# Windowed attention on one core: maxima before subtractions, and one sum and one reciprocal for both halves of a step

### Which function is being tuned?

```python
# 64 tokens a window, 8 heads of 16 channels; rope on q and k; windows of the last rows are masked
q = _rope2(q.reshape(-1, WS[0], WS[1], HD)).reshape(B_, HEADS, N, HD)
k = _rope2(k.reshape(-1, WS[0], WS[1], HD)).reshape(B_, HEADS, N, HD)
attn = jnp.einsum('bhnd,bhmd->bhnm', q * SCALE, k)
attn = attn.reshape(Bs, nWm, HEADS, N, N) + mask[None, :, None, :, :]
attn = jax.nn.softmax(attn, axis=-1).reshape(B_, HEADS, N, N)
out = jnp.einsum('bhnm,bhmd->bhnd', attn, v)
...
out = out.reshape(Bs * H * W, C) @ W_proj + b_proj
```

### Which lines change?

On VectorE, a step took maximum, difference, maximum, difference over its two halves. It now takes both maxima and then both differences. The two halves of `prob`, `total` and `inv` share one tile each, and one sum over 128 x 16 x 64 and one reciprocal over 128 x 16 stand where there were two of each; they wait for both exponentials. GpSimd waits for the one reciprocal before the first of its two multiplications. ScalarE and TensorE do what they did, on slices of the joint tile.

```diff
--- before.py
+++ after.py
@@ -315,11 +315,11 @@
         k_r = [sh.sb(ctx, f"at_k{i}", [P, QUAD]) for i in range(2)]
         k_bd = [sh.sb(ctx, f"at_k_bd{i}", [P, HEADS // 2, QUAD]) for i in range(2)]
         v_bd = [sh.sb(ctx, f"at_v_bd{i}", [P, 4, 4, 2 * HD]) for i in range(3)]
-        prob = [[sh.sb(ctx, f"at_prob{i}{p}", [P, HEADS, WIN]) for p in range(2)] for i in range(2)]
+        prob = [sh.sb(ctx, f"at_prob{i}", [P, 2, HEADS, WIN]) for i in range(2)]
         prob_t = [sh.sb(ctx, f"at_prob_t{p}", [P, 4, P]) for p in range(2)]
         top = [sh.sb(ctx, f"at_top{p}", [P, HEADS]) for p in range(2)]
-        total = [sh.sb(ctx, f"at_total{p}", [P, HEADS]) for p in range(2)]
-        inv = [[sh.sb(ctx, f"at_inv{i}{p}", [P, HEADS]) for p in range(2)] for i in range(2)]
+        total = sh.sb(ctx, "at_total", [P, 2, HEADS])
+        inv = [sh.sb(ctx, f"at_inv{i}", [P, 2, HEADS]) for i in range(2)]
 
         o_buf = [sh.sb(ctx, f"at_o{i}", [P, 16 * SIDE]) for i in range(2)]
 
@@ -420,11 +420,11 @@
             def step(n, j, row):
                 i = j % 2
                 rotate_k(n + 2, i)
+                pool.wait_ge(s["inv"], n + 1)
                 for p in range(2):
-                    pool.wait_ge(s["inv"], 2 * n + p + 1)
                     nc.gpsimd.tensor_tensor(
-                        prob[i][p][:, :, :], prob[i][p][:, :, :],
-                        inv[i][p][:, :].unsqueeze(2).broadcast_to([P, HEADS, WIN]),
+                        prob[i][:, p], prob[i][:, p],
+                        inv[i][:, p].unsqueeze(2).broadcast_to([P, HEADS, WIN]),
                         ALU.mult).then_inc(s["normed"], 1)
                 rotate_q(n + 2, i)
 
@@ -487,7 +487,7 @@
             def step(n, j, row):
                 for p in range(2):
                     act.wait_ge(s["shifted"], n * 2 + p + 3)
-                    nc.scalar.activation(prob[j % 2][p][:, :, :], prob[j % 2][p][:, :, :],
+                    nc.scalar.activation(prob[j % 2][:, p], prob[j % 2][:, p],
                                          ACT.Exp).then_inc(s["exped"], 1)
                     if p == 0:
                         if j == 2 and not row.first:
@@ -538,25 +538,25 @@
             def step(n, j, row):
                 i = j % 2
                 dve.wait_ge(s["scores"], n + 1)
+                src = [ps_s[:, :, QUAD * p:QUAD * (p + 1)].rearrange("p b (h m) -> p b h m", m=WIN) for p in range(2)]
+                split = [P, 2, HEADS // 2, WIN]
                 for p in range(2):
-                    src = ps_s[:, :, QUAD * p:QUAD * (p + 1)].rearrange("p b (h m) -> p b h m", m=WIN)
-                    out = prob[i][p][:, :, :].rearrange("p (b h) m -> p b h m", b=2)
-                    split = [P, 2, HEADS // 2, WIN]
+                    nc.vector.reduce_max(top[p][:, :].rearrange("p (b h) -> p b h", b=2), src[p], AX.X)\
+                        .then_inc(s["top"], 1)
+                for p in range(2):
                     dve.wait_ge(s["turned"], n * 2 + p + 1)
-                    nc.vector.reduce_max(top[p][:, :].rearrange("p (b h) -> p b h", b=2), src, AX.X)\
-                        .then_inc(s["top"], 1)
                     dve.wait_ge(s["top"], 2 * n + p + 1)
                     nc.vector.tensor_tensor(
-                        out, src, top[p][:, :].rearrange("p (b h) -> p b h", b=2).unsqueeze(3).broadcast_to(split),
+                        prob[i][:, p].rearrange("p (b h) m -> p b h m", b=2), src[p],
+                        top[p][:, :].rearrange("p (b h) -> p b h", b=2).unsqueeze(3).broadcast_to(split),
                         ALU.subtract).then_inc(s["shifted"], 1)
                 turn_k(n + 2)
                 if j >= 2 and not row.first:
                     add_projection(row, j - 2)
-                for p in range(2):
-                    dve.wait_ge(s["exped"], 2 * n + p + 1)
-                    nc.vector.reduce_sum(total[p][:, :], prob[i][p][:, :, :], AX.X).then_inc(s["summed"], 1)
-                    dve.wait_ge(s["summed"], 2 * n + p + 1)
-                    nc.vector.reciprocal(inv[i][p][:, :], total[p][:, :]).then_inc(s["inv"], 1)
+                dve.wait_ge(s["exped"], 2 * n + 2)
+                nc.vector.reduce_sum(total[:, :, :], prob[i][:, :, :, :], AX.X).then_inc(s["summed"], 1)
+                dve.wait_ge(s["summed"], n + 1)
+                nc.vector.reciprocal(inv[i][:, :, :], total[:, :, :]).then_inc(s["inv"], 1)
 
             def add_projection(row, i):
 
@@ -640,7 +640,7 @@
                     for hp in range(4):
                         last = nc.tensor.transpose(
                             ps_t[p][:, hp * P:(hp + 1) * P],
-                            prob[i][p][:, 2 * hp:2 * hp + 2, :].rearrange("p h m -> p (h m)"),
+                            prob[i][:, p, 2 * hp:2 * hp + 2, :].rearrange("p h m -> p (h m)"),
                             sh.const[:, C_ID:C_ID + P])
                     last.then_inc(s["turned"], 1)
```

### What does the profiler show before the change?

One profiled execution on the slowest core, in us unless ns is written; L12 is line 12 of the kernel. 1 busy time (PEld: TensorE's weight loads), 2 busy tenths in 40 slices (PEclk: granted clock), 3 DMA queues, 4 the chain that ended last, 5 costly groups with the idle time before them and its releaser, 6 DMA issues. The chain is left out here.

```text
span 2215.8 us, 72910 instructions
## 1 busy us (share of the span) xinstructions
PE 1995.7 (90%) x29714; PEld 1085.9 (49%) x29714; DVE 1636.2 (74%) x3427; ACT 1188.7 (54%) x2577; POOL 1055.0 (48%) x1235
## 2 busy tenths in 40 slices
PE   7799999999999999969992698989999989999996
PEld 6466666566666666646661233333444433333332
DVE  8799899989998999843336788886767655556553
ACT  7677777777777777732223454443444433343330
POOL 0688777877787778759203643331122211111100
PEclk9899999999999999989996899999999999999997
DMA  9011111111111111114447867864444434444434
GB/s 358 21 38 52 38 51 39 53 37 52 39 52 38 52 39 52 38 46 105 107 107 258 272 211 227 239 206 119 130 144 129 131 95 126 126 127 130 116 90 111
DMA packets 225594, 243.77 MB, mean 110 GB/s; under 512 B 125680, under 2 KB 192496, under 8 KB 225264
## 3 DMA queue, kind: packets, MB, share of 16 engines
q1 hardware_dynamic: 225264, 239.13, 36.2%
HBM read 92.48 MB, written 89.65 MB: 82 GB/s over the span
## 5 line engine op out<-in xcount | busy, mean ns | idle before, releaser
L1241 POOL TENSOR_SCALAR l_x<-l_x,l_scale,l_shift 128x384 f32<-128x384 f32 x192 | 150.4, 783 | 596.9 <-PE banks L1655 590.4
L425 POOL TENSOR_TENSOR at_prob<-at_prob,at_inv 128x512 f32<-128x512 f32 x288 | 294.2, 1042 | 116.7 <-DVE at_inv L559 111.5
L1613 PE MATMUL banks<-l_a,l_taps 128*32 128x384 f32 x3456 | 313.8, 494 | 19.0 <-ACT l_r L1313 19.0
L1628 PE MATMUL banks<-l_above,l_taps 128*32 128x384 f32 x1728 | 307.3, 489 | 5.8 <-ACT l_above L1328 3.7
L1324 ACT ACTIVATE l_above<-l_below 96x384 f32<-96x384 f32 x144 | 75.5, 524 | 439.6 <-DVE l_below L1499 226.5
L1628 PE MATMUL banks<-l_below,l_taps 128*32 128x384 f32 x1728 | 306.1, 489 | 0.0
L599 PE MATMUL banks<-at_xn,at_w 128*64 128x256 f32 x2336 | 286.0, 387 | 4.8 <-ACT at_xn L442 4.8
L490 ACT ACTIVATE at_prob<-at_prob 128x512 f32<-128x512 f32 x288 | 181.7, 631 | 164.8 <-DVE at_prob L549 162.9
L1485 DVE COPY l_old<-l_a 32x384 f32<-32x384 f32 x576 | 245.5, 426 | 11.4
L546 DVE TENSOR_REDUCE at_top<-banks 128x8 f32<-128x512 f32 x288 | 195.1, 677 | 45.9 <-PE banks L628 27.5
L599 PEld LDWEIGHTS banks<-at_xn,at_w 128*64 128x64 f32 x2336 | 155.6, 137 | 125.1 <-issue 53.4
(11 more groups left out here) (161 smaller groups left out, 3479.9 us busy)
## 6 DMA issues: line engine op xcount, KB each, us to landing
l_x<-both SPq DMA_DIRECT2D x48, 768.0 KB, 4.7
l_rows<-l_r SPq DMA_DIRECT2D x768, 48.0 KB, 2.0
l_work<-both SPq DMA_DIRECT2D x36, 768.0 KB, 6.0
at_k_bd<-at_k SPq DMA_DIRECT2D x584, 32.0 KB, 1.8
load_raw<-in_x SPq DMA_DIRECT2D x36, 512.0 KB, 6.5
both<-l_x SPq DMA_DIRECT2D x24, 768.0 KB, 3.9
out<-l_x SPq DMA_DIRECT2D x24, 768.0 KB, 4.5
both<-x_res SPq DMA_DIRECT2D x20, 768.0 KB, 3.6
```

The lines of the kernel that those rows point to most:

```text
L425: nc.gpsimd.tensor_tensor(prob[i][p][:, :, :], prob[i][p][:, :, :], inv[i][p][:, :].unsqueeze(2).broadcast_to([P, HEADS, WIN]), ALU.mult). ...
L1613: last = nc.tensor.matmul(grid(acc(k)[block_rows(c), :]), e[kind_of(k)][:, dy + 1, dx, :], a[:, k % A_RING, rows_, dx:dx + SIDE], start=(d ...
L1628: last = nc.tensor.matmul(grid(acc(k)[block_rows(c), :]), d[kind_of(k)][:, i, dx, block_rows(c)], of[i][:, groups(k), dx:dx + SIDE], start ...
```

### How fast was the old version?

| what | value |
|---|---|
| median of 3 runs | 2219.69 us (2217.18 to 2219.89) |
| span of the profiled execution | 2215.8 us |
| PE, whole span | 1995.7 us busy, 90% |
| DVE, whole span | 1636.2 us busy, 74% |
| ACT, whole span | 1188.7 us busy, 54% |
| POOL, whole span | 1055.0 us busy, 48% |
| 300 to 500 us (attention), 200 us: PE, DVE, ACT, POOL busy | 192.25, 184.56, 155.09, 158.63 us |
| granted TensorE clock in that stretch | 1.00 |

### Faster or slower?

New time over old: 1.0089, so slower.

The changed kernel takes 2239.68 us (median of 4 runs, 2235.16 to 2241.58), the kernel before 2219.79 us beside it: ratio 1.0089, 95% interval 1.0069 to 1.0108, so 20 us slower.

The account below looks back on a forecast made before the run. A four-engine attention ring, no single engine, was taken to bound the kernel: GpSimd starting 0.31 us later makes it 18.82 us instead of 18.51; about 0.75 us a row over 20 unmasked rows gives +15 us, 2235 us, range 2222 to 2246.

Parts of the forecast that it names:

- a ring through four engines: Attention stage, VectorE, GpSimd, ScalarE, TensorE: three steps take 18.51 us, 6.17 a step, and would become 18.82, 6.27 a step.
- the change is slower: Whole kernel: 2235 us, range 2222 to 2246; slower by over 0.2% given chance 0.76.
- GpSimd's start has no slack to give: GpSimd's scaling; rival with slack: steps fall from 6.17 to 5.97, 2204 us; faster by over 0.2% given 0.12.
- VectorE's relief is worth little: VectorE in attention: saves 0.48 us a step, but the relief stops at the ring.
- maxima and subtractions end 0.22 us sooner: VectorE, both maxima before both subtractions: at 676 and 691 ns, they end about 0.22 us sooner.
- a joint sum and reciprocal take 1.43 us instead of 1.69: VectorE: two sums and reciprocals take 1.69 us; as one pair, from 652 ns a sum, about 1.43.
- the first exponential, 0.5 us later behind both maxima: Attention step: the first exponential starts 0.5 us later, listed among what the change adds.
- in steps without a projection the scaling starts about 0.8 us later: GpSimd, steps without projection: the joint sum waits for the second exponential, so scaling starts about 0.8 us later.
- the masked rows do not change: Attention, masked rows: TensorE sets about 6.9 us a step, so nothing changes.
- an unmasked row costs 0.75 us more: Attention, six steps of an unmasked row, four projecting: about 0.75 us more; 20 of 24 rows, +15 us.
- The step that was mis-sized: GpSimd's start after the step's start: 5.46 - 0.22 + (1.43 - 0.90) = 5.77 us, 0.31 later.
- The joint pair: VectorE's one sum and one reciprocal: about 1.43 us, entering GpSimd's delay as 1.43 - 0.90, forecast 0.53.

### Why was the prediction right, and where its size was off?

**The main cause.** The attention is a ring through four engines: VectorE's first reciprocal lets GpSimd scale the probabilities; behind the scaling GpSimd rotates q; ScalarE's copy of the next q waits for that; behind the copy ScalarE turns probabilities and v, which TensorE's weighing waits for; and the weighing stands ahead of the projections and scores that VectorE needs. The changed kernel took 2239.68 us, the kernel before 2219.79. The change makes GpSimd wait for a reciprocal of both halves instead of the first half's, so the scaling starts 6.04 us after a step's first maximum instead of 5.54. That wait is the loss: with the maxima moved but sums and reciprocals for each half, the kernel took 2213.42 us; with nothing added but GpSimd's wait for both reciprocals it took 2245.37 us, against 2218.00 us of the kernel before. And with GpSimd's rotation of q put ahead of the scaling, which takes the scaling out of the ring, the whole change took 2207.02 us and the kernel before 2206.94 us: there the change costs nothing.

**Point by point.**

- That the change is slower, forecast at 2235 us (2222 to 2246), measured 2239.68 us: right, and for the reason given, the joint reciprocal inside the ring.
- That GpSimd's start has no slack to give: right. Had it had any, the time would have fallen to 2204 us; with GpSimd's wait for both reciprocals as the one difference, a kernel took 31.95 us more.
- That VectorE's relief is worth little: right. VectorE is busy 28.5 us less, and this went into waits. Ahead of the maxima it is idle 54.0 us instead of 33.0 in the stretch from 200 to 900 us.
- That maxima and subtractions end 0.22 us sooner in the new order: right. The last subtraction ends 2.49 us after the first maximum starts (425.04 - 422.55), before 2.74 (415.12 - 412.38). In these traces neighbours that don't need each other overlap: two maxima of 0.69 us take 1.29, while a subtraction behind its own maximum starts 0.03 us after its end (413.10 for 413.07). With sums and reciprocals for each half this order alone was worth 4.6 us.
- That a joint sum and reciprocal take 1.43 us instead of 1.69: close. From the start of the sum at 427.02 us to the end of the reciprocal the changed kernel's timeline shows 1.49 us. The Trainium skill (VectorE: DVE Perf Modes, section "The TRN2 errata") says that the latency of SBUF is exposed between instructions, so that one large tile pays it once and many small ones each time. The trace agrees: 1207 ns for 1024 elements a partition against 2 x 652 ns. It is a true saving of the engine's time and here a loss, since the result for the first 512 elements came 0.90 us after the sums began and now comes after 1.49.
- That the first exponential, 0.5 us later behind both maxima, isn't what costs: borne out. The new order alone is 0.2% faster than before.
- That in steps without a projection the scaling starts about 0.8 us later: right. In the first two steps of a row it starts 5.16 and 5.28 us after the first maximum (410.48 and 416.48 us), before 4.40 and 4.43 (400.87 and 406.19).
- That the masked rows do not change, being bound by TensorE at about 6.9 us a step: right, though only three of the six steps take 6.9. One masked row took 38.95 us before (474.15 to 513.10) and 38.91 after (485.79 to 524.70), by the starts of the first maxima. In the kernel before TensorE was busy 28.00 of the 28 us from 479 to 507.
- That an unmasked row costs 0.75 us more, +15 us in 20 rows: the mechanism was right and this term was too small. One row took 36.18 us before (406.19 to 442.37) and 37.18 after (404.40 to 441.58): 1.00 us, times 20 the 20 us measured.

**The step that was mis-sized** is the delay of GpSimd's start, forecast at 0.31 us and measured at 0.50 (5.54 to 6.04, in the third step of a row). Two parts make it up. The joint pair delays the scaling by 0.59 us behind the start of the sum (1.57 for 0.98), forecast 0.53. And the sum itself starts only 0.09 us sooner (4.47 us after the first maximum for 4.56), not 0.22: VectorE now reaches the rotation of k before TensorE has projected k, and waits. In every step of that row the rotation starts 1.13 or 1.14 us after TensorE begins that projection (425.11 - 423.98, 438.04 - 436.91); in the kernel before that was so in two steps of six, and in this one it was 1.36 (415.03 - 413.67). The prediction let VectorE run on its own between two sets of scores and had no term for that. The wait for k grew from 0.9 to 24.6 us over the stage.

Once in a row this wait is much longer. From one weighing to the next but one the changed kernel goes: 422.55 us (weighing and maximum both start there), 425.11 rotation of k, 428.59 scaling, 432.93 copy of q, 435.48 weighing, 12.93 us for two steps. TensorE's own work is about 5.97 a step (in the kernel before its projections of k at 413.67 and 419.64 lie that far apart), so the weighing comes 0.81 us late, k behind it too, and in that step the scaling starts 6.78 us after the first maximum instead of 5.56. In the row read above two of the six steps are about 0.7 us longer than before (6.00 for 5.31 and 6.84 for 6.21), and the other four 0.05 to 0.12 shorter.

How much a row pays can be checked against the ring. It goes from a maximum to the maximum three steps on, so the rings that start in the third and in the sixth step cover a row once. If they have no slack, the delay of the scaling in these two steps, added up, is what a row takes longer. The numbers agree in all four kernels, in us, one unmasked row each:

| kernel | scaling after first maximum, third and sixth step | delays added | a row of six steps | longer by | times 20 | measured, whole kernel |
|---|---|---|---|---|---|---|
| before | 5.54, 5.55 | | 36.19 | | | |
| maxima moved, nothing joint | 5.57, 5.31 | -0.21 | 35.99 | -0.20 | -4 | -4.6 |
| the same, GpSimd waits for both | 6.35, 6.11 | 1.37 | 37.58 | 1.39 | 28 | 27.4 |
| sums joint, maxima alternating | 6.26, 6.27 | 1.44 | 37.63 | 1.44 | 29 | 32.4 |
| the whole change | 6.04, 6.01 | 0.96 | 37.17 | 0.98 | 20 | 19.9 |

In the other two pairs of steps three apart, which hold one step without a projection each, the delays of the whole change add up to more than the row (1.27 and 2.07 us), so part of them falls into slack. The table is a reading of the traces and not a test, but by it the delay of GpSimd's start accounts for the loss, and its being larger than forecast for the 5 us above the forecast. Of the missing 0.19 us, 0.13 is by the trace the wait for k and 0.06 the joint pair; no run took the wait for k away by itself.

The Trainium skill (Perfetto Trace Analysis, section "Optimization Strategy") advises to look for the gaps of the engine one optimises for and for the semaphore and the instruction that end them. That is how the loss is read here: the gap on TensorE ahead of the weighing leads to ScalarE, that on ScalarE to GpSimd's q, and that on GpSimd (173.9 us in all for 111.5) to the reciprocal.

What stays open: with the joint pair and alternating maxima the kernel took 2250.44 us, 12 us above what was expected. The table accounts for most of it by a scaling that starts 0.7 us late. Of that 0.59 is the joint pair again, and 0.14 is a later start of the sum, for which the place of a wait among the subtractions is the likely reason but was not tested.

With q ahead of the scaling, VectorE's shorter step gains next to nothing: a row takes 35.48 us in the whole change (426.08 to 461.56) and 35.60 in the kernel before (397.38 to 432.98), both with q ahead. The traces show a reason: with the change VectorE's rotation of k starts 1.13 or 1.14 us after TensorE begins projecting k in five of these six steps, so it waits for k; without it the rotation starts 1.25 us or more after that in all six.

### What carries over to other kernels?

Joining two small operations saves the engine its fixed cost, but takes away the early first half of the result; before joining, ask who consumes that half and whether that consumer lies on the ring that sets the step. An engine that is far from always busy (GpSimd here, 158.63 of 200 us) can be on that ring by its order alone: here GpSimd's q stood behind a multiplication that nobody needed soon, and moving it ahead was worth 10 us and made the kernel indifferent to the joint sum. Follow a ring over several steps, and give each operation on it every one of its waits: the one left out here, VectorE's for the k of TensorE, is by the trace about a quarter of the 0.50 us by which GpSimd starts later. To test such a reading, add up the delays along one turn of the ring, as in the table above, and compare them with what the row takes longer.
